# Mamba block and two feed-forward blocks on eight cores: the decay terms on 128 partitions, the first chunk's exponents beside the z projection, fewer waits between stages

**Profiler page.** How to read it: one execution, slowest core, us unless ns; L and a number is a source line. 1 busy time by engine, 2 the same in 40 slices (tenths; PEclk the granted TensorE clock), 3 DMA queues, 4 the chain that set the end, 5 groups by cost and what they waited for, 6 DMA issues and landing times.

```text
span 1943.0 us, 25422 instructions; the slowest of 8 cores (1932.1 to 1943.0 us)
## 1 busy us (share of the span) xinstructions
PE 1719.0 (88%) x9461; PEld 825.9 (43%) x9540; DVE 879.3 (45%) x970; ACT 640.5 (33%) x835; POOL 421.2 (22%) x247
## 2 busy tenths in 40 slices
PE   1579887999965888888699997999999999999999
PEld 0335554444432444444244443444444444444443
DVE  2689866799824788887133331111111112221111
ACT  1343774666545555565133231110000111111000
POOL 6710573150423334343012220000000000000000
PEclk9989999999976999999899998999999999999999
DMA  9312230222463122222947769028226721211222
GB/s 182 129 64 89 88 131 33 32 35 71 98 184 119 66 79 69 87 78 79 210 108 195 196 210 157 5 40 216 100 106 125 114 33 21 34 17 41 108 109 98
DMA packets 91485, 192.25 MB, mean 99 GB/s; under 512 B 17300, under 2 KB 47124, under 8 KB 90100
## 3 DMA queue, kind: packets, MB, share of 16 engines
q1 hardware_dynamic: 40436, 136.15, 21.1%
q0 software_dynamic: 49264, 54.25, 18.0%
q10 hardware_dynamic: 1664, 0.20, 0.1%
HBM read 185.01 MB, written 50.73 MB: 121 GB/s over the span
## 4 chain that ended last, share of the span: by engine, by line
PE 42%; DMA 7%; POOL 1%; issue 0%; SPq 0%; DVE 0%; ACT 0%; DVEq 0%; POOLq 0%; ACTq 0%
PE P L1496 26%; PE P L1518 16%; DMA s_dram<-F_xp 4%; DMA F_w<-w_u 2%; DMA F_xp<-x_own 1%; POOL F_xp L1374 1%; DMA F_h1g<-h_dram 1%; SPq L1440 0%; DMA hnT_dram<-F_hnT 0%; POOL F_wd L1386 0%; DVE F_hnT L1572 0%; DVE F_h L1589 0%; PE PS L1470 0%; SPq L1433 0%; DVE F_io L1596 0%
## 5 line engine op out<-in xcount | busy, mean ns | idle before, releaser
L1496 PE MATMUL P<-F_x,F_w 128*128 128x512 bf16 (+1 forms) x2944 | 643.9, 381 | 32.8 <-PEq L977 17.9
L1496 PEld LDWEIGHTS P<-F_x,F_w 128*128 128x128 bf16 (+1 forms) x2944 | 288.4, 98 | 381.1 <-issue 43.3
L1589 DVE TENSOR_TENSOR F_h<-F_h,P 128x512 bf16<-128x512 bf16 (+1 forms) x184 | 126.5, 687 | 514.9 <-PE P L1496 471.4
L1550 ACT ACTIVATE F_h<-P 128x512 bf16<-128x512 f32 (+1 forms) x184 | 109.7, 596 | 656.7 <-PE P L1496 656.6
L1518 PE MATMUL P<-F_wd,F_h 128*128 128x512 bf16 x996 | 224.4, 379 | 1.7 <-issue 0.3
L1596 DVE SCALAR_TENSOR_TENSOR F_io<-P,F_io 128x1024 f32<-128x1024 f32 x32 | 39.2, 1225 | 282.9 <-PE P L1518 282.9
L1518 PEld LDWEIGHTS P<-F_wd,F_h 128*128 128x128 bf16 x1024 | 98.9, 98 | 123.8 <-issue 6.8
L1172 DVE TENSOR_TENSOR s_E<-s_E,s_G 128x512 bf16<-128x512 bf16 x128 | 117.5, 932 | 50.3 <-ACT s_E L1272 48.5
L1091 PE MATMUL P<-wout,s_ynT 128*128 128x512 bf16 x496 | 125.4, 381 | 8.1 <-DVE s_xn L1196 7.1
L598 DVE SCALAR_TENSOR_TENSOR acc<-xbc,c_convw,acc 128x1024 bf16<-128x1024 bf16 x108 | 130.6, 1277 | 0.0
L535 PE MATMUL P<-Wx,u_own 128*128 128x512 bf16 x501 | 113.3, 386 | 18.7 <-ACT zst L923 18.1
(11 more groups left out here) (184 smaller groups left out, 1842.7 us busy)
## 6 DMA issues: line engine op xcount, KB each, us to landing
stg<-x_own SPq DMA_DIRECT2D x32, 512.0 KB, 3.7
F_io<-s_dram SPq DMA_DIRECT2D x32, 512.0 KB, 3.5
F_w<-w_g POOLq DMA_DIRECT2D x10, 1024.0 KB, 18.0
F_w<-w_u POOLq DMA_DIRECT2D x10, 1024.0 KB, 24.7
stg<-x_pre SPq DMA_DIRECT2D x16, 512.0 KB, 4.8
Wx<-w_in POOLq DMA_DIRECT2D x8, 1024.0 KB, 16.5
sz_dram<-zst SPq DMA_DIRECT2D x32, 256.0 KB, 3.0
s_xn<-w_out POOLq DMA_DIRECT2D x16, 512.0 KB, 4.5
```

What stands on the lines that cost most here:

```text
L1496: mm = e.matmul(pr[0:kw, ts(j, 512)], w[:, o:o + kw], xs, start=(dc == 0), stop=(dc == NDC - 1))
L1550: e.activation(Hh[0:kw, o:o + 512], pairs[u % 3][0:kw, 0:512], AF.Silu, scale=SCL if n == 0 else 1.0).then_inc(f_si, 1)
L1589: e.tensor_tensor(Hh[0:kw, o:o + 512], Hh[0:kw, o:o + 512], pairs[u % 3][0:kw, 512:1024], ALU.mult).then_inc(f_rel, 1)
```

**Timings so far.**

| what | us |
|---|---|
| median of 3 runs | 1949.01 (1947.09 to 2036.66) |
| profiled execution, its own time | 1944.65 |
| profiled execution, span of the slowest core | 1943.0 |
| spans of the 8 cores | 1932.1 to 1943.0 |
| granted TensorE clock, mean of each core | 0.970 to 0.973 of full speed |
| TensorE busy | 1719.0 (88%) |
| VectorE / ScalarE / GpSimd busy | 879.3 / 640.5 / 421.2 |
| first TensorE instruction starts | 24.48 |
| last z matmuls end, about | 585.1 |
| first scan matmul of chunk 0 that uses the state | 611.87 |
| last matmul of the scan ends | 936.55 |
| first matmul of the first FFN | 954.47 |

**Reference program.**

```python
def mamba2_mixer(u, in_proj_w, conv_w, conv_b, dt_bias, A_log, D, ssm_norm_w, out_proj_w):
    zxbcdt = jnp.einsum('bld,ed->ble', u, in_proj_w)
    z, xBC, dt = jnp.split(zxbcdt, [D_INNER, D_INNER + CONV_DIM], axis=-1)
    ...
    xBC = jax.nn.silu(jnp.transpose(conv, (0, 2, 1)) + conv_b)
    x, Bm, Cm = jnp.split(xBC, [D_INNER, D_INNER + NGROUPS * D_STATE], axis=-1)
    dt = jax.nn.softplus(dt + dt_bias)
    A = -jnp.exp(A_log)
    dA = jnp.exp(dt * A)

    def step(h, inputs):
        dA_t, dt_t, B_t, x_t, C_t = inputs
        dBx = jnp.einsum('bh,bn,bhp->bhpn', dt_t, B_t, x_t)
        h = h * dA_t[:, :, None, None] + dBx
        y = jnp.einsum('bhpn,bn->bhp', h, C_t)
        return (h, y)
    ...
    y = rmsnorm(y * jax.nn.silu(z), ssm_norm_w)
    return jnp.einsum('ble,de->bld', y, out_proj_w)
...
    residual = hidden_states
    h = rmsnorm(hidden_states, norm_w)
    h = mamba2_mixer(h, ...)
    h = residual + h
    residual = h
    h = rmsnorm(h, post_norm_w)
    h = jnp.einsum('bli,di->bld', jax.nn.silu(jnp.einsum('bld,id->bli', h, gate_w))
                   * jnp.einsum('bld,id->bli', h, up_w), down_w)
    return residual + h
...
x = L0_attn_hidden_states
xn = _layernorm(x, axis=-1)
x = x + _L0_attn_ref(xn, ...) + _L0_ffn_ref(xn, ...)   # second FFN: int32 weights / 127
```

**Modification.**

- The dt projection puts four quarters of 512 tokens (`TQ`) with 32 heads each on 128 partitions: 32 matmuls of 512 columns into one bank, with weights padded by zeros (`Wdt`). All steps on the decay terms then work on 128 x 512 in place of 32 or 96 x 2048; a matmul with a block matrix `c_blk` gives the sums of the later quarters. The terms go through DRAM to come back in the layout of 32 partitions.
- The constants are loaded in two lots. TensorE and ScalarE wait at first for three of them alone, and the first projections stand between the norms of `x_pre`. GpSimd issues the projection weights in steps, by the progress of the norms.
- B and C products stand at z units 14 and 16 (22 and 27 before). The exponents of chunk 0, its x transposes, its decay scores and `xw` are made beside z units 19 to 28; round -1 of the scan is gone. The scaling of `w_out` moves from ScalarE to VectorE.
- SyncE no longer ends the scan block with a wait for the `h1` stores; GpSimd and SyncE wait for them in the FFN block. `VN` becomes 16 (8 before). SyncE's reading of `h1` also waits for four FFN units (`f_u` 4).

```diff
+TQ = T // 4
...
-    consts = ((c_fconst, fconst_h), (c_ident, ident_b_h), (c_dtb, dtb_bc), (c_A, alog_bc),
-              (nwcol, nwcol_h), (c_convw, conv_w), (c_convb, conv_b), (c_identf, ident_f_h),
-              (c_smask, smask_h), (c_mask, mask_h), (c_dcol, dcol_h), (c_ssmcol, ssmcol_h))
-    NKL = len(consts)
+    consts0 = ((c_fconst, fconst_h), (c_ident, ident_b_h), (nwcol, nwcol_h))
+    consts = ((c_dtb, dtb_bc), (c_A, alog_bc), (c_convw, conv_w), (c_convb, conv_b),
+              (c_identf, ident_f_h), (c_blk, blk_h), (c_smask, smask_h), (c_mask, mask_h),
+              (c_dcol, dcol_h), (c_ssmcol, ssmcol_h))
+    NK0, NKL = len(consts0), len(consts)
+    k_0 = sem("k_0")
...
+    Wdt = cv("Wdt", rs + 61440, [128, NDC * 224], BF16)
...
     def lam_rows(e, c, done):
-        e.dma_start(Rl[c % 2][96:99, :],
-                    bass.AP(lam_dram.tensor, c * NH * Q,
-                            [[NCH * NH * Q, 3], [1, NH * Q]])).then_inc(done, 16)
+        e.dma_start(bass.AP(Rl[c % 2], 96 * NH * Q, [[NH * Q, 3], [Q, NH], [1, Q]]),
+                    bass.AP(lam_dram.tensor, (c // 4) * NH * TQ + (c % 4) * Q,
+                            [[128 * TQ, 3], [TQ, NH], [1, Q]])).then_inc(done, 16)
+
+    def exponents(e, c, j, bank):
+        e.matmul(bank, c_ident[:, :], bass.AP(c_mask, 0, [[128, 128], [0, 4], [1, 128]]),
+                 start=True, stop=False)
+        e.matmul(bank, Ll[0:99, ts(c)], Rl[c % 2][0:99, ts(j, 512)],
+                 start=False, stop=True).then_inc(s_el, 1)
+
+    def decay_scores(e, c, j):
+        b, o = E[j // 2], (j % 2) * 512
+        e.wait_ge(s_ex, 8 * c + j + 1)
+        e.tensor_tensor(bass.AP(b, o, [[1024, 128], [128, 4], [1, 128]]),
+                        bass.AP(b, o, [[1024, 128], [128, 4], [1, 128]]),
+                        bass.AP(G, c * Q, [[NCH * Q, 128], [0, 4], [1, 128]]),
+                        ALU.mult).then_inc(s_eg, 1)
+
+    def per_head(buf, o):
+        return bass.AP(buf, o, [[buf.shape[1], 128], [1, 16], [0, HPD]])
+
+    def x_weigh(e, c, a):
+        e.wait_ge(s_xe, 2 * c + a + 1)
+        if c:
+            e.wait_ge(s_s, 2 * (c - 1) + a + 1)
+        e.tensor_tensor(xw[:, ts(a, 1024)], x_tok[c % 2][:, ts(a, 1024)],
...
+    BK = [PS[:, :], P1[:, 0:512], P1[:, 512:1024]]
+    EB = {22: (0, 1, 2), 25: (3, 4, 5), 28: (6, 7)}
...
-            e.wait_ge(k_ld, 16 * NKL)
-            for w, n, s_ in ((Wb, 352, w_l[4]), (Wx[0], 512, w_l[0]), (Wx[1], 512, w_l[1]),
-                             (Wx[2], 512, w_l[2]), (Wx[3], 512, w_l[3])):
-                e.wait_ge(s_, 16)
+
+            def scale_x(g):
+                e.wait_ge(w_l[g], 16)
                 for dc in range(NDC):
-                    mm = e.tensor_scalar(w[:, ts(dc, n)], w[:, ts(dc, n)], nwcol[:, dc:dc + 1], None,
-                                         ALU.mult)
+                    mm = e.tensor_scalar(Wx[g][:, ts(dc, 512)], Wx[g][:, ts(dc, 512)],
+                                         nwcol[:, dc:dc + 1], None, ALU.mult)
                 mm.then_inc(w_sc, 1)
+
+            e.wait_ge(b_wz, 1)
+            e.dma_start(bass.AP(Wdt, 96, [[NDC * 224, 128], [224, NDC], [1, 32]]),
+                        bass.AP(w_in.tensor, DIP - 32, [[DIP, 128], [128 * DIP, NDC], [1, 32]])
+                        ).then_inc(w_ld, 16)
+            load_x(0)
+            e.wait_ge(k_0, 16 * NK0)
+            e.wait_ge(w_l[4], 16)
+            e.wait_ge(w_ld, 16)
+            for dc in range(NDC):
+                e.tensor_scalar(Wb[:, ts(dc, 256)], Wb[:, ts(dc, 256)], nwcol[:, dc:dc + 1], None, ALU.mult)
+                wd = Wdt[:, dc * 224 + 96:dc * 224 + 128]
+                mm = e.tensor_scalar(wd, wd, nwcol[:, dc:dc + 1], None, ALU.mult)
+            mm.then_inc(w_sc, 1)
+            e.wait_ge(a_u, 8)
+            load_x(1)
+            scale_x(0)
+            e.wait_ge(a_u, 12)
+            load_x(2)
+            e.wait_ge(a_u, 15)
+            load_x(3)
+            for g in range(1, 4):
+                scale_x(g)
...
             e.wait_ge(p_a, 2)
-            e.dma_start(bass.AP(gam_dram.tensor, 0, [[1, NH], [NH, NCH]]),
-                        gs[:, :], allow_slow_non_contiguous=True).then_inc(p_gd, 16)
-            e.wait_ge(p_v, 4)
-            e.wait_ge(p_rm, 2)
-            e.tensor_copy(Ll[0:96, :], Db[0:96, :]).then_inc(p_L, 1)
-            e.wait_ge(p_v, 5)
-            e.wait_ge(p_L, 1)
-            e.tensor_tensor(Db[0:96, :], Db[0:96, :], Ll[0:96, :], ALU.subtract).then_inc(p_L, 1)
-            e.wait_ge(p_L, 2)
-            e.tensor_copy(Ll[32:64, :], Db[32:64, :]).then_inc(p_L, 1)
-            e.wait_ge(p_L, 3)
-            e.tensor_copy(Ll[64:96, :], Db[64:96, :]).then_inc(p_L, 1)
-            e.wait_ge(p_L, 4)
-            e.tensor_tensor(Db[64:96, :], Db[64:96, :], Ll[64:96, :], ALU.subtract).then_inc(p_L, 1)
-            e.wait_ge(p_L, 5)
-            e.tensor_copy(Ll[64:96, :], Db[64:96, :]).then_inc(p_L, 1)
+            e.dma_start(gam_dram, gs[:, :]).then_inc(p_gd, 16)
+            e.wait_ge(p_v, 13)
+            e.dma_start(bass.AP(lam_dram.tensor, 0, [[TQ, 128], [128 * TQ, 3], [1, TQ]]),
+                        bass.AP(T3, 0, [[3 * TQ, 128], [TQ, 3], [1, TQ]])).then_inc(p_st, 16)
+            e.wait_ge(p_v, 18)
+            e.dma_start(bass.AP(lml_dram.tensor, 0, [[TQ, 128], [128 * TQ, 3], [1, TQ]]),
+                        bass.AP(L3, 0, [[3 * TQ, 128], [TQ, 3], [1, TQ]])).then_inc(p_st, 16)
             e.wait_ge(p_gd, 16)
             e.dma_start(gam[:, :], bass.AP(gam_dram.tensor, 0, [[0, 128], [1, NCH * NH]])
                         ).then_inc(p_gd, 16)
-            e.wait_ge(p_v, 12)
+            e.wait_ge(p_one, 1)
+            e.wait_ge(p_st, 32)
             for g in range(3):
-                e.dma_start(bass.AP(lam_dram.tensor, g * NCH * NH * Q,
-                                    [[Q, NH], [NH * Q, NCH], [1, Q]]),
-                            bass.AP(T3, 32 * g * T, [[T, 32], [Q, NCH], [1, Q]])
-                            ).then_inc(p_st, 16)
-            e.wait_ge(p_L, 6)
-            for f in range(2):
-                wout_load(e, f)
-            e.wait_ge(p_st, 48)
+                e.dma_start(bass.AP(Ll, 32 * g * T, [[T, 32], [TQ, 4], [1, TQ]]),
+                            bass.AP(lml_dram.tensor, g * 128 * TQ, [[TQ, 32], [NH * TQ, 4], [1, TQ]])
+                            ).then_inc(p_ll, 16)
             e.wait_ge(b_mm, UN[(1, "z", 15, 0)] + 1)
             for c in range(2):
+                e.dma_start(Rl[c][0:96, :], sel_h).then_inc(p_sel, 16)
                 lam_rows(e, c, p_rl)
-            for f in range(2, NWF + 2):
+            e.wait_ge(p_wt, 1)
+            wout_load(e, 0)
+            e.wait_ge(p_g, 2)
+            e.wait_ge(p_b, 2)
+            for f in range(1, 4):
                 wout_load(e, f)
-            e.wait_ge(p_rl, 32)
+            e.wait_ge(p_pd, 2)
+            for a in range(2):
+                x_weigh(e, 0, a)
+            for f in range(4, 16):
+                wout_load(e, f)
             e.wait_ge(p_gd, 32)
...
-            def proj(own, kind, f, h):
-                pr = take((own, kind, f, h))
-                if kind == "dt":
-                    if own:
-                        e.wait_ge(a_ev, 16 + 8 * (h + 1))
-                    else:
-                        e.wait_ge(a_ev, 8 * (h + 1))
-                    if not own and h == 0:
-                        e.wait_ge(w_sc, 1)
+            def proj_dt(own):
+                pr = take((own, "dt", 0, 0))
+                e.wait_ge(a_ev, 16 * (own + 1))
+                for q in range(4):
+                    for dc in range(NDC):
+                        o = dc * 224 + 96 - 32 * q
+                        mm = e.matmul(pr[:, 0:512], Wdt[:, o:o + 128], u_rhs(own, q, dc),
+                                      start=(q == 0 and dc == 0), stop=(q == 3 and dc == NDC - 1))
+                mm.then_inc(b_mm, 1)
...
-            e.wait_ge(k_ld, 16 * NKL)
+            e.wait_ge(k_0, 16 * NK0)
             for i in range(NTIL):
                 norm_pre(i)
-            proj(0, "dt", 0, 0)
-            proj(0, "dt", 0, 1)
-            proj(0, "raw", 16, 0)
-            proj(0, "raw", 16, 1)
+                if i == 7:
+                    proj(0, 16, 0)
+                if i == 10:
+                    proj(0, 0, 0)
+            proj(0, 16, 1)
+            proj_dt(0)
+            proj(0, 0, 1)
+            e.wait_ge(k_ld, 16 * NKL)
             for dc in range(NDC):
-                mm = e.matmul(PB[:, 0:128], Wb[:, dc * 352 + 128:dc * 352 + 256],
+                mm = e.matmul(PB[:, 0:128], Wb[:, dc * 256 + 128:dc * 256 + 256],
                               u_pre[:, (15 * 8 + dc) * 128:(15 * 8 + dc + 1) * 128],
                               start=(dc == 0), stop=(dc == NDC - 1))
             mm.then_inc(b_ct, 1)
+            e.wait_ge(b_dv, 9)
+            e.matmul(PS[:, 0:1], c_blk[:, :], sfx[0][:, 0:1], start=True, stop=True).then_inc(b_q, 1)
...
```

(195 more changed lines are left out.)

314 lines of the change are left out of this document (115 added, 199 removed).

**After the run.** The kernel needs nearly the same time, 0.27% more.

The changed kernel took 1954.87 us (median of 11 runs; 1951.05 at best), the kernel before 1949.01 us (1946.11 at best). The ratio is 1.0027 with an interval of 1.0016 to 1.0038: slower by a quarter of a per cent, where 1923 us was predicted. Ratios and intervals leave out the runs in which the cores of a die ran at a lower clock, three of eleven for either kernel, and the medians of the others are 1953.0 and 1948.6 us. The profiled execution's slowest core has a span of 1949.5 us against 1943.0, with TensorE busy for 1720.8 us (88%), VectorE for 852.1, ScalarE for 614.1 and GpSimd for 389.5.

The account below looks back on a forecast made before the run. TensorE (88% busy) was taken to bound the kernel, so only its idle stretches could be won. Terms: 22 + 29 + 10 - 35 = 26 us; 1949 - 26 = 1923 us, 1892 to 1943 us 8 times in 10.

Parts of the forecast that it names:

- The step on the first FFN: First FFN: VN moves tile work back 28 us, group 4's wait becomes about 41 us, group 2 some 7 late; loss 35.
- A rival: First FFN, in the follow-up experiments: DMA traffic ahead of group 4 sets its arrival near 1200 us, whatever the order.
- the gains: Everything before the first FFN's units: start 22 us, z to scan 29 us, scan to FFN 10 us; 61 us together.
- The start: Kernel start: sixteenth norm transpose near 70 us, earlier projections, a shorter dt chain; gain 22 us, 12 to 30 possible.
- The second half of the term: Kernel start: about 14 us of projections done before or between the norms.
- From z to the scan: z to scan: the 18.05 us wait goes, some 15 us of setup won, less 4 us for new waits; gain 29 us.
- From the scan to the first FFN: Border from scan to FFN: of 17.92 us idle some 8 to 10 us go, first weight slices still landing; gain 10 us.
- The rival named in the prediction: Whole kernel: groups 2, 3 and 4 collide with h1 traffic, costing 65 us; start gives 12, z border 20; about 1972 us.

**Why the prediction was wrong on the time though its largest loss was right.**

**The main cause.** The change won 29.3 us before the first FFN and lost 34.5 us in it to two waits for weights, and that loss hangs on one constant, the FFN unit at which the tiles' norm work begins (16 in place of 8). With that constant back at 8 the changed kernel took 1920.6 us (0.9876 of the kernel before, 0.9833 to 0.9919) in place of 1954.9 (1.0027). With it raised to 16 in the kernel before, and nothing else, that kernel took 1982.0 us (1.0185, 1.0161 to 1.0208). And with the constant at 16 but weight group 4 issued ahead of w_d2 (the down-projection weights), the time was 1911.1 us (0.9823, 0.9800 to 0.9845). So the late tiles in themselves cost no more than the shorter wait, 7.73 us for group 2; the order of GpSimd's program does. It issues w_d2 and group 4 only behind the store of the last normed tile, so the tile's 28 us of delay went over to a load with a deadline. TensorE waited 39.66 us for group 4 where it had waited 12.88.

**The step on the first FFN held.** The prediction said: eight units of 3.47 us move the last tile back by 28 us, the wait for group 4 grows from 12.88 to about 41 us, group 2 comes 7 us late, loss 35. Measured were 39.66 us and 7.73 us, and a loss of 34.5. One detail was off: group 2 hangs on the first normed tile and not on the second (the x load of the fourth tile is issued at 1012.28 us, ahead of the second tile's store at 1012.79), which moves by the same 28 us. In the trace such a loss shows as a wait of TensorE that a DMA ends, and, in GpSimd's program, a wait for a stored tile just ahead of that DMA's issue. A rival was that the bandwidth set the arrival, since in both traces group 4 landed near 1200 us. It falls: with group 4 issued at 1120 us, ahead of w_d2, it was there in time with the same amount of traffic.

**The step that failed is the gains: 61 us predicted, 29.3 measured.** All three terms were too large, and for the same reason: each counted on the wait that the change removes and gave too little to what stood behind it.

*The start: 22 us predicted, 7.1 measured (at the x-projection of the last slice, 146.44 us in place of 153.57).* The prediction took the wait for constants (VectorE's first 20.21 us) as the cost, and put the sixteenth norm transpose near 70 us, 12.6 earlier than before; it came at 79.53, 3.1 earlier. The wait for the constants did go, but VectorE then waited for the tiles:

```profile
43.33 0.94 POOL L314 DMA_DIRECT2D Wx<-w_in  x1 [16.49 <-DVE ubf L643]
...
56.52 1.29 DVE L635 BATCH_NORM_STATS2 bst<-stg 128x6 f32<-128x512 f32 x2 [7.42 <-DMA stg<-x_pre]
61.72 0.92 POOL L314 DMA_DIRECT2D Wx<-w_in  x1 [4.47 <-DVE ubf L643]
...
74.62 1.29 DVE L635 BATCH_NORM_STATS2 bst<-stg 128x6 f32<-128x512 f32 x2 [4.87 <-DMA stg<-x_pre]
```

These are VectorE's and GpSimd's timeline of the changed kernel: behind each load of x weights (43.33, 61.72 us) comes a wait for a tile (7.42, 4.87 us). In all, VectorE waited 33.7 us for tiles up to 85 us, against 20.2 for constants and 19.5 for tiles before, so only 6 us of 39.7 were gone. With the three weight loads held until the last norm, those waits fell to 19.3 us, the sixteenth transpose stood at 70.7 us in place of 79.5, and the kernel took 0.35%, or 7 us, less. That the weight loads on GpSimd's queue hold up the tiles on SyncE's is so shown. The Trainium skill, on the page "DMA: Bandwidth & Descriptors", section "SWDGE vs HWDGE vs iDMA", has GpSimd's DMAs and SyncE's run on the same engines, each of which takes turns between their queues; the measured 8.8 us agree. The second half of the term, about 14 us of projections before or between the norms, was of the right kind and about twice too large: with them moved behind the norms the kernel took about 7 us more, and the last slice's projection began 5.4 us later.

*From z to the scan: 29 us predicted, 29.0 - 7.1 = 21.9 measured.* The prediction's sum was the 18.05 us wait, plus the 27 us of setup less 7 us of matmuls moved into z and so about 5 us of border, less 4 us for new waits. The 18.05 us wait at the z evacuation is gone as expected, but the new wait and the border are each some 5 us longer than that. The new wait is TensorE's 9.32 us at 512 us for VectorE's copies of B and G, and VectorE's own timeline shows these behind a decay step that waited for ScalarE. The border has 10.07 us of idle; the row at 581 us is the last scaling of w_out ahead of it:

```profile
498.26 0.69 DVE L782 TENSOR_TENSOR Db<-Db,s_La 128x512 f32<-128x512 f32 x1 [10.24 <-ACT s_gs L1022]
...
510.73 1.22 DVE L817 CAST s_G<-P 128x1024 bf16<-128x1024 f32 x1
...
581.08 0.75 DVE L833 TENSOR_SCALAR wout<-s_ws,c_ssmcol 128x1024 bf16<-128x1024 f32 x1 [1.97 <-DMA s_ws<-w_out]
```

The z matmuls end at 572.8 us, yet the border lifts at 582.9, 1.1 us behind the end of the last scaling of w_out, and it is 1.1 us on all eight cores. The other work of the block was done by 577.1, so at least the 4.8 us from there to 581.8 are w_out's loads and scalings. Neither reading was tested by moving the copies or the scalings; both rest on the order of events in the traces.

*From the scan to the first FFN: 10 us predicted, 1.5 measured.* The prediction held the missing wait for the h1 store to be the larger part of the 17.92 us. Idle only fell to 16.42. That wait was never the last one: in the kernel before, SyncE had its h1 stores in and then still stood at the block's end, for 3.7 to 7.7 us on the eight cores, here on the slowest:

```profile
SPq L977 <- PEq L977: 6.2, 1, 6.2
```

What came last were GpSimd's weight loads. Its timeline at that border, first of the kernel before and then of the changed one:

```profile
923.41 0.93 POOL L1252 DMA_DIRECT2D F_w<-w_u  x1
954.61 0.56 POOL L1366 DMA_DIRECT2D c_postw<-post_w_bc  x1 [30.27 <-POOLq L977]
```

```profile
895.62 0.94 POOL L1317 DMA_DIRECT2D F_w<-w_u  x1
925.33 0.56 POOL L1429 DMA_DIRECT2D c_postw<-post_w_bc  x1 [28.76 <-POOLq L1063]
```

In both, the next block opens some 30 us behind the issue of the last of eight weight loads. In the changed kernel the longest of these took 28.6 us to land, which is 924.2 us at the latest (if it was the last one issued), and SyncE, TensorE and GpSimd go on at 924.9 to 925.3. The other cores agree: worked out in the same way, the border lifts 0.5 to 0.7 us behind the last landing on every core of both kernels. The prediction had named these loads ("still have to land") but put no price on their landing. With two of the eight moved into the next block the idle fell to 13.06 us on the slowest core, since the other six were still out for 24 to 27 us on seven cores. On the eighth they landed within 14.6 us, before the scan's last matmul ended, and the border's idle was 2.62 us, though the last h1 store had been issued only 0.7 us before the border lifted. So the border waits for GpSimd's loads and not for the h1 store. Why the loads came early on that one core isn't known. What the kernel would gain without any of the eight loads there wasn't measured.

**The sum.** 7.1 + 21.9 + 1.5 = 30.5, less 1.2 us that the scan's chunks took longer (chunk 0 alone 20.8 against 18.3 us), is 29.3; less 35.5 is -6.2 us. The rival named in the prediction, 1972 us, had the gains near their true size (32 us for start and z) but nearly doubled the FFN loss, 65 us for three late groups; the traces show 34.5 and no wait for group 3. That the measured time lies between it and the forecast is owed to the gains alone.

**What to carry to other kernels.**

When side work is moved later, read the program of every engine that takes part in it to the end: whatever is issued behind that work moves too, and a load with a deadline must be put ahead of it (here 2% of the kernel between two orders of the same loads). Price a wait that is removed by what ends second, not by its length: behind the constants stood the tiles, behind the h1 store GpSimd's weight loads, and the second could be read in the trace of the kernel before. And when an engine is to start earlier on data that comes by DMA, hold back the loads that nobody needs yet.

**What the runs showed of the hardware.**

- A border between two blocks opened only when the loads that GpSimd had outstanding had landed, though the next block's first matmuls don't use the last weight slice: 0.5 to 0.7 us behind the last landing on all eight cores of both kernels (28.6 us from issue to landing, 16.42 us of idle on the slowest). Where the loads had landed before the work ended, on one core of one run, the border took 2.62 us.
- Small pieces are dear, and so is the queue. DMA queues of the changed kernel from 885 to 930 us (packets, MB, share of the 16 engines' time), and below them GpSimd's queue from 1016 to 1048 us, where it moves two of the FFN's long weight loads:

```profile
DMA packets 9446, 8.32 MB, mean 185 GB/s; under 512 B 8432, under 2 KB 8432, under 8 KB 8944
...
q0 software_dynamic: 8320, 2.10, 50.3%
q1 hardware_dynamic: 1123, 6.19, 41.8%
```

```profile
q0 software_dynamic: 2080, 2.10, 46.5%
```

  GpSimd's 2.10 MB in packets of some 252 B took 50.3% of 45 us, which is 22.6 us of all 16 engines; the same 2.10 MB on the same queue in packets of some 1,010 B took 46.5% of 32 us, 14.9 us, and SyncE's queue was at 41.8% in both stretches. So the small pieces cost 1.5 times as much. SyncE's queue took 18.8 us of the engines for 6.19 MB, which is 3.0 us for each MB against 7.1 in GpSimd's long pieces and 10.8 in its small ones; GpSimd's loads also convert from int32 to bf16, and how much of that difference is the queue and how much the conversion no run separates. The eight loads of 256 KB, in flight together, landed 20.7 us (w_g) and 26.9 us (w_u) after their issue (medians; the longest took 28.6), where the two loads of 1,024 KB of a group took 17 and 25 us. The Trainium skill's page "DMA: Bandwidth & Descriptors", in the table under "Specifications", asks for at least 512 B in a transfer to run at line rate; the small packets were under it, and the factor of 1.5 agrees.
